# A graph network layer: node halves four edge groups behind their edges in place of five

### What is the reference?

```python
edge_in = concatenate([edges, nodes[receivers], nodes[senders]], -1)
h = relu(edge_in @ We1 + be1)
new_edges = h @ We2 + be2
agg = segment_sum(new_edges, receivers, N)
h2 = relu(concatenate([agg, nodes], -1) @ Wn1 + bn1)
out = layernorm(nodes + h2 @ Wn2 + bn2)
```

### What was edited?

`LAG` goes from 5 to 4. The wait before a window load goes from the group three steps back to the group two steps back. Since h now has the parity of s, buffer slots `1 - s` become `s` and the counts that they are waited for by follow. `KNOWN_GROUPS` stays 2. Group 5 is no longer turned ahead in the step before its own.

```diff
-    LAG = 5
-    KNOWN_GROUPS = LAG - 3
+    LAG = 4
+    KNOWN_GROUPS = LAG - 2
...
-                        if s == 0 and not (isinstance(i, int) and not 1 < i <= EPAIRS + 1):
-                            sp.wait_ge(rec_out[1], 16 * (i - 1) + 16 * (isinstance(i, int) and i == EPAIRS + 1))
-                            sp.sem_inc(sp_passed, 1)
-                        elif s == 1 and not (isinstance(i, int) and not 0 < i <= EPAIRS):
-                            sp.wait_ge(rec_out[0], 16 * i)
+                        if not (isinstance(i, int) and not 0 < i <= EPAIRS):
+                            sp.wait_ge(rec_out[s], 16 * i + 16 * (s == 1 and isinstance(i, int) and i == EPAIRS))
                             sp.sem_inc(sp_passed, 1)
                         if load_next:
-                            load_windows(h + 1, first, s, not (half_is(i, s, -1) or half_is(i, s, 0)))
+                            load_windows(h + 1, first, 1 - s, not (half_is(i, s, -1) or half_is(i, s, 0)))
...
                         if nodes_too:
-                            pe.wait_ge(x_in[1 - s], 32 * (i - 2 + s))
-                            turn_x(h, 1 - s, first)
+                            pe.wait_ge(x_in[s], 32 * (i - 1))
+                            turn_x(h, s, first)
...
                         if nodes_too:
-                            pe.wait_ge(windows_in[1 - s], 16 * BLOCKS * (i - 2 + s))
+                            pe.wait_ge(windows_in[s], 16 * BLOCKS * (i - 1))
                             pe.wait_ge(onehot_made, h + 1)
-                            add_messages(h, 1 - s, 0)
+                            add_messages(h, s, 0)
...
                         if has_half(i, s):
-                            make_onehots(h, 1 - s, i - 3 + s)
+                            make_onehots(h, s, i - 2)
                         if has_half(i, s, -2):
-                            norm_nodes(h - 2, 1 - s, i - 4 + s)
+                            norm_nodes(h - 2, s, i - 3)
```

More of the change, by code:

```diff
@@ L862, in step @@
                         if nodes_too:
-                            pe.wait_ge(x_in[1 - s], 32 * (i - 2 + s))
-                            turn_x(h, 1 - s, first)
+                            pe.wait_ge(x_in[s], 32 * (i - 1))
+                            turn_x(h, s, first)
                         if has_half(i, s, -1):
-                            add_messages(h - 1, s, 1)
+                            add_messages(h - 1, 1 - s, 1)
                         if edges_too and s == 0:
@@ L871, in step @@
                         if nodes_too:
-                            hide_x(h, 1 - s, first)
+                            hide_x(h, s, first)
                         if has_half(i, s, -1):
@@ L1114, in step @@
                         if nodes_too:
-                            copy_nodes(h, 1 - s, first or half_is(i, s, 1))
+                            copy_nodes(h, s, first or half_is(i, s, 1))
                         if has_half(i, s, -1):
@@ L1130, in step @@
                         if has_half(i, s, 2):
-                            load_x(h + 2, 1 - s, nodes_too)
+                            load_x(h + 2, s, nodes_too)
                         if nodes_too:
@@ L1134, in step @@
                         if has_half(i, s, -2):
-                            store_half(h - 2, 1 - s)
+                            store_half(h - 2, s)
                         if edges_too:
@@ L1398, in step @@
                         if has_half(i, s):
-                            make_onehots(h, 1 - s, i - 3 + s)
+                            make_onehots(h, s, i - 2)
                         if has_half(i, s, -2):
-                            norm_nodes(h - 2, 1 - s, i - 4 + s)
+                            norm_nodes(h - 2, s, i - 3)
                         if has_half(i, s, -1):
-                            sum_nodes(h - 1, s, half_is(i, s, 1))
+                            sum_nodes(h - 1, 1 - s, half_is(i, s, 1))
                         if s == 0 and has_edges(i) and not is_first(i):
```

### What did one profiled run look like?

The page is one execution under the profiler, slowest core; times in us unless marked ns, Lnnn a source line. Parts: engine busy times, 40 slices in busy tenths (PEclk is TensorE's granted clock), DMA queues, the critical chain, the costliest instruction groups (busy, mean ns, idle before and its releaser), DMA issues.

```text
span 896.8 us, 31009 instructions
## 1 busy us (share of the span) xinstructions
PE 864.1 (96%) x8293; PEld 764.1 (85%) x8293; DVE 707.0 (79%) x2721; ACT 426.0 (48%) x888; POOL 649.9 (72%) x604
## 2 busy tenths in 40 slices
PE   6889999999999999999999999999999999999984
PEld 6678988889888888898888888888988888889874
DVE  7336878887887887887887887888888788788786
ACT  1334455554554554544544545545455455454431
POOL 6677777777777777777777777777777777777200
PEclk8699999999999999999999999999999999999998
DMA  4487889999889888898998998988988988989761
GB/s 99 101 205 179 219 224 235 214 230 228 223 224 230 222 223 227 228 227 218 232 220 220 229 218 226 235 212 227 235 217 222 228 224 224 227 226 229 189 170 58
DMA packets 384844, 188.78 MB, mean 211 GB/s; under 512 B 186393, under 2 KB 368898, under 8 KB 384817
## 3 DMA queue, kind: packets, MB, share of 16 engines
q1 hardware_dynamic: 150333, 78.72, 37.0%
q10 hardware_dynamic: 215668, 90.44, 36.7%
q0 software_dynamic: 18816, 19.31, 10.4%
HBM read 136.58 MB, written 51.75 MB: 210 GB/s over the span
## 4 chain that ended last, share of the span: by engine, by line
PE 91%; DVE 5%; issue 1%; DMA 1%; ACT 1%; POOL 0%; ACTq 0%; DVEq 0%; SPq 0%; POOLq 0%
PE ps_nh L834 20%; PE ps_msg L807 10%; PE ps_nh L799 10%; PE ps_msg L780 10%; PE ps_s L731 7%; PE ps_eh L748 5%; PE ps_new L816 5%; PE ps_node L789 4%; PE ps_eh L768 3%; PE ps_er L718 3%; PE ps_er L740 3%; PE ps_eh L762 3%; PE ps_s L762 2%; PE ps_eh L750 1%; PE ps_eh L749 1%
## 5 line engine op out<-in xcount | busy, mean ns | idle before, releaser
L607 POOL DMA_INDIRECT sender<-in_x,gather_ids x196 | 228.8, 1167 | 59.8 <-issue 59.2
L603 POOL DMA_INDIRECT edge_recv<-in_x,gather_ids x196 | 218.8, 1117 | 67.1 <-issue 61.6
L612 POOL DMA_INDIRECT edge_recv<-in_x,gather_ids x196 | 200.3, 1022 | 60.1 <-issue 51.2
L1031 ACT ACTIVATE nhid<-ps_nh,bn_c 128x512 f32<-128x512 f32 x196 | 135.4, 691 | 189.2 <-PE ps_nh L834 154.9
L834 PE MATMUL ps_nh<-onehot,windows 128*128 128x128 f32 x1568 | 217.2, 282 | 0.0
L834 PEld LDWEIGHTS ps_nh<-onehot,windows 128*128 128x128 f32 x1568 | 190.1, 191 | 16.7 <-issue 16.6
L1340 DVE SCALAR_TENSOR_TENSOR sum_t<-ps_msg,bn_c,node_t 128x512 f32<-128x512 f32 x98 | 73.6, 751 | 90.8 <-PE ps_msg L807 80.1
L1387 DVE TENSOR_TENSOR onehot<-place,in_block 128x1024 f32<-128x1024 f32 x98 | 120.1, 1226 | 0.0
L1346 DVE BATCH_NORM_STATS2 stats<-ps_new 128x6 f32<-128x64 f32 x784 | 112.1, 217 | 4.5 <-PE ps_new L816 4.5
L799 PEld LDWEIGHTS ps_nh<-node_t,wn_xx 64*128 64x128 f32 x1568 | 95.5, 188 | 22.3 <-issue 22.3
L799 PE MATMUL ps_nh<-node_t,wn_xx 64*128 64x128 f32 x1568 | 109.2, 279 | 4.3 <-ACT nhid L1031 4.3
(11 more groups left out here) (133 smaller groups left out, 1260.5 us busy)
## 6 DMA issues: line engine op xcount, KB each, us to landing
windows<-messages SPq DMA_DIRECT2D x784, 65.0 KB
messages<-rec ACTq DMA_DIRECT2D x97, 260.0 KB
xt<-in_x ACTq DMA_DIRECT2D x195, 128.0 KB
out<-res ACTq DMA_DIRECT2D x97, 256.0 KB
xwin<-in_x SPq DMA_DIRECT2D x196, 96.0 KB
edge_recv<-in_edge_attr ACTq DMA_DIRECT2D x97, 128.0 KB
edge_recv<-in_x,gather_ids POOLq DMA_INDIRECT x392
rel_b<-rels SPq DMA_DIRECT2D x49, 128.0 KB
```

What stands on the lines that cost most here:

```text
L603: pool.indirect_dma_start(out=edge_recv[:, s, u, D:2 * D], out_offset=None, in_=x, in_offset=bass.IndirectOffsetOnAxis(ap=gather_ids[:, s, ...
L607: pool.indirect_dma_start(out=sender[:, s, u * D:(u + 1) * D], out_offset=None, in_=x, in_offset=bass.IndirectOffsetOnAxis(ap=gather_ids[: ...
L612: pool.indirect_dma_start(out=edge_recv[:, s, u, D:2 * D], out_offset=None, in_=x, in_offset=bass.IndirectOffsetOnAxis(ap=gather_ids[:, s, ...
L1031: act.activation(nhid[:, w, :], ps_nh2[w][:, :], ACT.Relu, bias=bn1_c[:, 0:1]).then_inc(n_relu, 1)
```

### How fast was the old version?

| | us |
|---|---|
| median of 3 runs | 902.2 (900.35 to 904.17) |
| profiled execution | 898.55, span 896.8 |
| TensorE matmul busy | 864.1 (96%) |
| VectorE busy | 707.0 (79%) |
| GpSimd busy | 649.9 (72%) |
| ScalarE busy | 426.0 (48%) |

### What was predicted before the run?

TensorE was taken to bound the kernel where both halves run together, but not in the head and tail. One edge-only and one node-only step becoming one joint step saves 7.3 + 6.4 - 8.5 = 5.2 us: 897.0 us, range 893.5 to 900.5.

### Did it help?

Faster: a run takes 1.1% less time than it did.

| | before | after |
|---|---|---|
| median, us | 901.4 (900.35 to 904.17, 4 runs) | 891.58 (891.29 to 892.42, 4 runs) |
| profiled execution, us | 898.55 | 891.29 |
| span of it, us | 896.8 | 889.5 |
| ratio | | 0.9885, 95% interval 0.986 to 0.9911 |

The change makes the kernel 9.8 us faster, twice what was forecast. The profiled execution of before lies 2.9 us under its median, so the two traces show only 7.3 us of it.

The account below looks back on a forecast made before the run.

Parts of the forecast that it names:

- the right sign: Whole kernel: faster, chance 0.58, against 0.34 for within 0.5% and 0.08 for slower.
- the two ends: Edge-only head and node-only tail: steps of 7.3 and 6.4 us become one joint step of 8.5, saving 5.2 us.
- the middle: Where edges and nodes run together: TensorE's matmuls set the rate, a joint step costs 8.5 us, no steady cost expected.
- The store wait: Window requests in the middle: store issued 6.2 us earlier has landed by then; a late window has a few us of room.
- The rival forecast: Late stores delay windows and receiver rows; 48 pairs stall 0.3 us each, 14 us, giving 911 us; chance of slower 0.08.

### Why the forecast had the right sign and half the size

The forecast was 897.0 us, 5.2 us under the time before. Measured were 891.6, 9.8 under it, and 8.1 under it when both were timed again. The profiled executions show 7.3 us of this (spans of 896.8 and 889.5 us) and 6.7 us in a second pair. The larger part of it is what was forecast: the two ends, where an edge-only and a node-only step have become one joint step, give 5.3 us (3.6 in the second pair). The rest was not forecast: the middle, where edges and nodes run together, gives 2.0 us (3.2), because TensorE waits less for gathered rows.

**The ends: right.** The forecast turned one edge-only step and one node-only step into one joint step, 7.3 + 6.4 - 8.5 = 5.2 us. In the first two traces the end after the last even group fell from 59.6 to 53.6 us, the pair in the head that now holds the first half's work grew from 14.6 to 15.6 us, and the start was 0.2 us shorter: 5.3 us. Start and end vary from one execution to the next: over three traces each they are 130.2 to 130.5 us with five behind and 125.0 to 126.6 with four. With one gather of twelve left out on both sides they are 128.0 and 122.8 us, 5.1 us apart.

**The store wait: the right outcome, but not by the margin that was assumed.** The forecast estimated that the store of the group two steps back has landed when the windows are asked for, and held a late one to be harmless. The second half is what the runs show. SyncE now waits for that store 30 times between 130 and 830 us, 19.0 us in all and 1.1 us at most, where it never waited for a store before; but TensorE has no wait for windows. With only this wait made later, five groups behind, the kernel took 900.1 against 901.3 us, so it costs nothing. The rival forecast, 0.3 us lost in each pair, did not come.

**The middle: the step that failed.** The forecast read "busy in nearly all of each step" as a rate set by the matmuls alone, and so held a joint step at 8.5 us on both sides. The rate before was not the matmuls' own. Before, 45 pairs took 766.6 us (767.5 in a second profile); after, 764.5 (764.3); with one gather of twelve left out, when TensorE does not wait for gathers at all, 762.7 with five behind and 762.5 with four. So before, the 45 pairs held 4.0 us of waiting for an even group's last gathered rows (17.03 against 16.95 us a pair), in some twenty pairs and mostly under 0.3 us each; after, they held 2.0 us. **The main cause of the miss that the traces show is this: the change also removed half or more of those waits, 2.0 us in the first two traces and 3.2 in the second two.** Of what is left after, 1.1 us is one wait at 104.7 us, of a kind that all three traces with four behind have (1.0 to 1.3 us) and the two of the kernel before have not. From 130 us on there are 3.1 to 5.1 us of such waits in three profiles with five behind (the kernel before twice, and its slots changed) and 0.4, 0 and 0 us in three with four behind.

**What was tried for why the waits shrink.** Not the later request for windows: with it alone, 3.2 us of waits stay. Not the buffer slots, which the odd and the even distance give to opposite steps: exchanged, five behind took 899.7 us against 900.0 and kept 5.1 us of waits, four behind took 892.4 against 891.9 and had none from 130 us on. With six behind, 2.5 us were left, fewer than with five, so they do not grow steadily with the distance.

**What the kept traces show of it.** Gathers and TensorE are nearly tied. GpSimd issues a pair's twelve gathers one after the other, 0.3 us apart: 11.4 us for the eight of the even group and 5.0 for the four of the odd one, 17.0 us in all with the gaps, beside TensorE's 16.95. Where TensorE does not wait, it begins an even group's transposes 2.95 us after the last of its gather instructions ends; where it waits, it begins some 0.23 us after the rows have landed. So a landing later than 2.72 us after that end makes it wait.

Two things differ with the distance. One is the landing. The rows land later than that in 18 to 31 of 42 groups in the five traces with five behind (3.0 to 3.4 us at the latest), in 3 to 5 of 42 in the three with four (2.8 to 2.9 at the latest), and in 16 with six.

The other is the order of GpSimd and VectorE. With five behind it flips now and then. The fourth gather normally starts 0.2 us after VectorE's instruction that writes `xparts` (the low parts of the receiver rows) and takes 1.6 us; in 48 of 210 groups, each of them after a group for which TensorE waited, it starts together with that instruction or ahead of it, takes 0.94 us, and the eight gathers take 10.0 to 10.6 us and the next group's eight 12.4. With four behind it starts 0.3 us after that instruction, and all 126 groups take 11.4 to 11.6 us. Why the rows land later with five, and why this start lies 0.1 us further behind with four, stays open; which of the two brings about the other is not shown.

**What is left over.** The traces differ by 7.3 and 6.7 us and the medians by 9.8 and 8.1, so 1.4 to 2.5 us of the gain stand in no trace. The time before also moved from one set of runs to the next (medians 899.5 to 901.4), so that the gain is 8 to 10 us. One source is likely, but only argued: 12 of 46 executions of the kernel before have a mean granted clock of 0.980 to 0.982 and a median of 902.3 us, the other 34 have 0.983 to 0.989 and 900.0 us, and all 13 on record with four behind have 0.983 or more. Both profiles of the kernel before are of the higher kind (0.983 and 0.984), so where the others lose clock is not seen. Dummy matmuls ahead of group 6, where TensorE waits 2 us, left the kernel before at 900.3 us against 899.5 and so gained nothing.

### What carries over to other kernels?

An engine that the profile calls 99.9% busy (699.3 of 700 us here) can still be paced in part by another: take the shortest interval between repeats of a stage as the floor, and compare the mean with it, before a joint step's measured time is used as a constant. Here 45 pairs at 0.09 us over the floor hid 4 us. Look at the whole stretch for this, not at a part from its middle: the kernel after looks free of waits from 130 us on and has a wait of 1.1 us at 104.7 us. Shortening the distance between two pipelined stages turns an end step of each into a joint one; that sum can be read from the trace and held, but what the new order does to a tight second resource needs a run.

### What did the runs show of the hardware?

- A gather that GpSimd issues takes 0.94 us when VectorE runs nothing as it starts (all 87 such gathers of before from 100 us on took 0.94 to 0.96), and also when VectorE runs `rec<-ps_msg`, which reads PSUM (44 gathers, 0.94 to 0.95 us). It takes 1.07 to 1.22 us when it starts inside `res<-res,rstd` (86) and 1.54 to 1.66 inside `xparts<-xwin,xparts` (30), both with two inputs in SBUF. The fourth gather of a group, when it starts just ahead of `xparts`, takes 0.94 us. Timeline of before, the fourth gather inside and just ahead of it:

```profile
109.15 0.95 DVE L1318 TENSOR_TENSOR xparts<-xwin,xparts 128x768 fp32r<-128x768 f32 x1
109.36 1.56 POOL L607 DMA_INDIRECT sender<-in_x,gather_ids  x1 [0.30 <-issue]
...
126.31 0.94 POOL L607 DMA_INDIRECT sender<-in_x,gather_ids  x1 [0.30 <-issue]
126.37 0.95 DVE L1318 TENSOR_TENSOR xparts<-xwin,xparts 128x768 fp32r<-128x768 f32 x1
```

  So the gathers' pace hangs on what VectorE does as each one starts, which makes it elastic. The Trainium skill, "GPSIMD Engine Reference", section "1. Specifications", says that GpSimd's interfaces to SBUF are shared with VectorE, with contention for VectorE instructions in a 2-port performance mode or with two SBUF inputs; the trace agrees, 1.56 against 0.94 us for the same gather inside and ahead of an instruction with two SBUF inputs.

- TensorE's granted clock fell to half, 1.2 GHz, at waits for group 6 of 3.5 us (for 3.4 us) and 5.7 us (for 6.8 us), and at a wait of 3.0 us for group 2 in the kernel with the dummy matmuls (at 37.5 us, for 3.4 us). It did not fall at waits of 2.0 and 2.3 us. In every trace it also fell at 16 to 19 us, around a wait of 2.3 to 2.4 us, and stood at half for 10 to 24 us; so the length of a wait alone does not tell whether it falls. The same eight matmuls took 1.92 us after the 3.5 us wait, part of them at the low level, and 1.06 at the high one. So a distance of six costs more in the head than its steps. The Trainium skill, "TensorE: Matmul & The Clock Gate", section "Part 1: The HAM clock gate (the "warmup" mystery)", says that the array is throttled to 1.2 GHz when idle and released by activity; the runs with those waits agree.
